# The place of the next tile's gate projection in a gated scan with a ternary FFN

**Profiler page.** How to read it: one execution, slowest core, us unless ns; L and a number is a source line. 1 busy time by engine, 2 the same in 40 slices (tenths; PEclk the granted TensorE clock), 3 DMA queues, 4 the chain that set the end, 5 groups by cost and what they waited for, 6 DMA issues and landing times.

```text
span 231.1 us, 3045 instructions
## 1 busy us (share of the span) xinstructions
PE 199.2 (86%) x1178; PEld 121.7 (53%) x1178; DVE 143.4 (62%) x215; ACT 137.9 (60%) x129; POOL 132.4 (57%) x117
## 2 busy tenths in 40 slices
PE   6589958587069997999999999999999999948994
PEld 4455422132059483444369864444798544416883
DVE  3897999999995299959919768344253162620022
ACT  2167961458980199867597945666975366481000
POOL 1582728999989980287299803773950046755000
PEclk9889995999859999999999999999999999995899
DMA  6789596400136804900080158001702300000014
GB/s 206 230 296 262 169 171 195 87 0 0 31 64 122 151 3 154 209 1 3 19 162 0 48 161 157 3 0 37 144 3 75 106 3 0 0 0 0 3 45 136
DMA packets 44197, 19.99 MB, mean 86 GB/s; under 512 B 33796, under 2 KB 43928, under 8 KB 44184
## 3 DMA queue, kind: packets, MB, share of 16 engines
q1 hardware_dynamic: 43728, 19.40, 34.0%
q10 hardware_dynamic: 456, 0.40, 0.6%
HBM read 7.22 MB, written 4.19 MB: 49 GB/s over the span
## 4 chain that ended last, share of the span: by engine, by line
PE 64%; DVE 14%; ACT 6%; POOL 6%; issue 5%; DMA 2%; ACTq 0%; SPq 0%; DVEq 0%; POOLq 0%
PE slot L533 23%; PE slot L615 22%; PE slot L600 14%; PE slot L610 4%; DVE bn L688 3%; POOL zn L323 2%; DVE xn L712 2%; DMA rows<-in_L_attn_X_dram 2%; POOL rsqrts L310 2%; POOL g_lo L364 2%; ACT gelu L481 2%; ACT g_hi L464 2%; DVE halves L692 1%; DVE state L820 1%; DVE halves L694 1%
## 5 line engine op out<-in xcount | busy, mean ns | idle before, releaser
L364 POOL TENSOR_TENSOR g_lo<-gelu,g_hi 128x1024 f16<-128x1024 f32 x32 | 67.6, 2131 | 58.9 <-ACT g_hi L464 58.9
L481 ACT ACTIVATE gelu<-slot,par 128x1024 f32<-128x1024 f32 x32 | 35.5, 1113 | 44.3 <-PE slot L600 42.9
L600 PE MATMUL slot<-x_hi,w1T 128*128 128x512 f16 x128 | 39.5, 391 | 10.2 <-DVE state L810 3.9
L600 PE MATMUL slot<-x_lo,w1T 128*128 128x512 f16 x128 | 39.4, 391 | 0.0
L464 ACT CAST g_hi<-gelu 128x1024 f16<-128x1024 f32 x32 | 32.8, 1040 | 0.0
L615 PE MATMUL slot<-w2T,g_hi 128*128 128x256 f16 x256 | 31.8, 287 | 0.0
L835 DVE TENSOR_TENSOR rows<-slot,rows 128x512 f32<-128x512 f32 x16 | 10.8, 689 | 32.9 <-PE slot L615 32.9
L615 PEld LDWEIGHTS slot<-w2T,g_hi 128*128 128x128 f16 x256 | 26.5, 103 | 4.1
L615 PE MATMUL slot<-w2T,g_lo 128*128 128x256 f16 x256 | 28.6, 273 | 0.0
L615 PEld LDWEIGHTS slot<-w2T,g_lo 128*128 128x128 f16 x256 | 25.0, 98 | 3.1
L600 PEld LDWEIGHTS slot<-x_hi,w1T 128*128 128x128 f16 x128 | 12.3, 100 | 27.1 <-issue 7.9
(11 more groups left out here) (83 smaller groups left out, 250.8 us busy)
## 6 DMA issues: line engine op xcount, KB each, us to landing
out_dram<-rows SPq DMA_DIRECT2D x16, 256.0 KB, 2.1
rows<-in_L_attn_X_dram SPq DMA_DIRECT2D x3, 1024.0 KB, 6.2
rows<-in_L_attn_X_dram SPq DMA_DIRECT2D x4, 256.0 KB, 4.3
g_hi<-in_L_ffn_W_dram SPq DMA_DIRECT2D x1, 1024.0 KB, 5.7
gate<-in_L_ffn_W_dram SPq DMA_DIRECT2D x1, 1024.0 KB, 5.1
gelu<-in_L_attn_Wa_dram ACTq DMA_DIRECT2D x1, 256.0 KB, 3.8
gelu<-in_L_attn_Wb_dram SPq DMA_DIRECT2D x1, 256.0 KB, 6.0
gelu<-in_L_attn_Wc_dram SPq DMA_DIRECT2D x1, 256.0 KB, 6.1
```

Source lines behind the costliest of these rows:

```text
L364: nc.gpsimd.tensor_tensor(g_lo[:, f, :], gelu[:, f % G_BUFFERS, :], g_hi[:, f, :], ALU.subtract).then_inc(g_lo_done, 1)
L481: nc.scalar.activation(gelu[:, f % G_BUFFERS, :], up_slot(t, f)[:], ACT.Gelu, bias=par[:, B1 + f:B1 + f + 1], scale=1.0 / ROW_SCALE).then_ ...
L600: mm = nc.tensor.matmul(dst[:, c], w1T[:, f, k, :], xs[:, half_subs(half), k, :], start=(k == 0 and n == 0), stop=(k == KB - 1 and n == 1))
```

**Old kernel.**

| what | value |
|---|---|
| median of 3 runs | 231.66 us (231.63 to 234.93) |
| the profiled execution | 232.92 us, span 231.1 us |
| busy: PE, DVE, ACT, POOL | 199.2, 143.4, 137.9, 132.4 us |
| chain of waits by engine | PE 64%, DVE 14%, ACT 6%, POOL 6%, issue 5%, DMA 2% |
| PE busy, 91 to 135 us (tile 1 and its end) | 43.50 of 44.00 us |
| PE busy, 135 to 180 us (tile 2 and its end) | 45.00 of 45.00 us |
| mean granted TensorE clock | 0.948 of full speed |

**Task.**

```python
xn = layernorm(x)
# gated scan, on a second layernorm of xn
Z  = layernorm(xn) * gamma + beta
A  = sigmoid(Z @ Wa.T + ba)
P  = cumprod(A, axis=1)
S  = cumsum((Z @ Wb.T + bb) / (P + 1e-8), axis=1)
attn = (Z @ Wc.T + bc) * P * (h0 + S) + xn
# FFN, weights rounded to -1, 0, 1
ffn = gelu(xn @ ternary(W1).T + b1) @ ternary(W2).T + b2
out = x + attn + ffn
```

**Patch.** In every tile that has a next one, `project_gates(t + 1)` stands between the `g_hi` part and the `g_lo` part of the down projection.

```diff
                         elif f == 5:
                             project_in(t, 1)
                             project_read(t, 1)
-                if 1 <= t < TILES - 1:
-                    project_gates(t + 1)
                 pe.wait_ge(mixed_done, KB * t + 2)
                 if t == 0:
                     pe.wait_ge(w2_turned, 16 * KB)
 ...
                         pe.wait_ge(g_hi_done, FB * t + f + 1)
                         for s in range(h * HSUBS, (h + 1) * HSUBS):
                             down(s, f, g_hi)
-                if t == 0:
-                    project_gates(1)
+                if t + 1 < TILES:
+                    project_gates(t + 1)
                 pe.wait_ge(g_lo_done, FB * t + FB)
                 for s in range(SUBS):
                     for f in range(FB):
```

**Predicted.** TensorE was taken to bound the kernel where the change acts. Tile 1 loses 7.3 - 0.5 + 1.56 = 8.4 us and tile 2 4.35 + 2.96 = 7.3, together 15.7, so 247.3 us, range 242.5 to 250.5.

**After the run.** Slower: a run takes 5.8% more time than it did.

The changed kernel takes 246.17 us, the median of 4 runs (245.37 to 247.19), against 232.3 us before on the same chip (four runs, with one more than ahead of the prediction): a ratio of 1.0577 over all runs, 95% interval 1.0481 to 1.0673. It is slower by 13.9 us. The profiled execution took 245.84 us, its span is 244.1 us, 13.0 more than the span before.

The account below looks back on a forecast made before the run.

Parts of the forecast that it names:

- The wait that tile 3, the last, has in the kernel before will appear in tiles 1 and 2, at its length: Ahead of the down projection in tiles 1 and 2: TensorE waits for ScalarE's mixed state, 4.35 us a tile.
- The clock will fall behind the hole, at 2.96 us a tile: First half of the high part, tiles 1 and 2: clock at 0.50, so 7.33 us against 4.37, 2.96 more.
- a clock kept up: Behind the wait in tiles 1 and 2: the clock does not fall, and the kernel takes 241.4 us.
- Tile 1 will end as tile 0 does: End of tile 1: decay scans and norm run ahead of the output sums on VectorE, ending 1.56 us behind the low part.
- Only the output sums will carry the late gate into the next tile: End of tile 1: the next up projection waits for VectorE's output sums, 1.56 us, the only such wait counted.
- The sum: Whole kernel: tile 1 loses 8.4 us, tile 2 7.3, tiles 0 and 3 keep their order; 15.7 us, so 247.3 us.
- The way to the other side: End of the up projection: ScalarE has the mixed state ready, 0.50 us is saved, 231.2 us; chance of faster 0.01.

**Why the prediction was right in its mechanism, and where its sizes were off.**

The prediction was 247.3 us with a range of 242.5 to 250.5, slower; the kernel took 246.17 us, against 232.3 before. The total is nearer than the rise: 15.7 us were forecast on top of 231.66, and 13.9 measured on top of 232.3, so part of the nearness is luck with the base.

The main cause is the hole that the gate's matmuls used to fill. Ahead of the down projection TensorE waits for a scaled scan state that ScalarE makes behind two gelus and the casts of the last FFN blocks. In the kernel before the next gate was projected in that stretch in tiles 1 and 2; moved behind the high part, the gate's matmuls cost the same 5.18 us as before, and TensorE stands 4.35 us in each of the two tiles, 8.7 of the 13.0 us by which the span grew. The next largest part is the clock behind these holes, 1.37 + 2.57 = 3.9 us.

Point by point:

- *The wait that tile 3, the last, has in the kernel before will appear in tiles 1 and 2, at its length.* It did, 4.35 us in both. Moving the state ahead of one gelu and two casts on ScalarE cut the holes to 2.91 and 1.46 us and the time from 246.17 to 239.89 us; the same move in the kernel before, whose gate fills the stretch, changed nothing (ratio 0.9999, 0.9959 to 1.004). With the gate moved in tile 2 alone the kernel took 239.72 us, against 233.06 for the runs of before beside it: about half of the whole price.
- *The clock will fall behind the hole, at 2.96 us a tile.* It fell to 0.50, the 1.2 GHz level, in both tiles; this term was sized too high. It was taken from one row, tile 3 of one execution, and measured 1.37 us in tile 1 and 2.57 in tile 2; tile 3 itself went from 2.96 to 1.72 with the same hole. The same trace of before held a second such row: behind the 7.76 us for which tile 0 waits, the clock cost 1.36 us. With the mean of the two rows the forecast rise would have been 14.1 us and not 15.7. With 18 matmuls whose result nothing uses in the hole the granted clock stayed at 1.00, the first half of the high part took 4.42 us in both tiles, and the kernel 242.93 us, 9.9 above the runs of before beside it; the prediction had 241.4 for a clock kept up, 9.7 above its base. The Trainium skill, "TensorE: Matmul & The Clock Gate", Part 1, names two states of the clock, 1.2 and 2.4 GHz, and says that the same kernel shows different counts of slow matmuls at its start from run to run. The trace agrees on the levels, 0.50 and 1.00, and varies likewise in mid-kernel, with costs from 1.37 to 2.96 us behind holes of one length.
- *Tile 1 will end as tile 0 does, 1.56 us behind the low part, for VectorE's order of decay scans, norm and output sums.* The mechanism was right, the term too high: 0.92 us. The norm ahead of the sums took 2.65 us there and 3.29 in tile 0, and those 0.64 us are the whole difference; in tile 0 of the changed kernel a norm of 2.82 us went with a wait of 1.09.
- *Only the output sums will carry the late gate into the next tile: the sum had no other wait for it.* That held. The gate's sigmoid starts 17.3 and 18.5 us behind the last up block in tiles 1 and 2, where it started 5.6 behind it, and the logarithms and the next tile's first gelu come later with it. Yet TensorE has no other wait at the start of tile 2 beyond 0.1 us ahead of its third up block, and none at the start of tile 3. With the holes made shorter by moving the state and the gate left late, the wait at the start of tile 2 stayed at 0.91 us.
- *The sum.* Tile 1 was put at 8.4 us and measured 6.3, tile 2 at 7.3 and measured 7.2. Tile 2 is nearer than its terms: the clock was put 0.4 too high there, and 0.3 us of matmul drain and a later up block were not in the sum. Tile 3 was taken as unchanged and gave 1.2 back by its clock; the stretch ahead of tile 1, with the same instructions, came out 0.7 longer, mostly by the clock in tile 0. That makes 13.0.

The way to the other side, that ScalarE would have the state ready in time, did not come up: ScalarE was busy 4.33 of the 4.35 us of the hole.

**What to carry to other kernels.**

Before moving work out of a busy stretch, look for the same stretch somewhere in the trace without that work: here the last tile, which has no next gate, showed the hole and its clock in advance. Independent matmuls belong where the engine would otherwise wait for another; behind a part that has all its inputs they fill nothing. Take the clock's price behind a hole as a spread (1.4 to 3.0 us here) and not from one row; read every hole that the trace has.

**What was not expected of the hardware.**

The norm of the tile after next on VectorE, eight instructions on 128 x 256 float32, takes 4.59 us in tile 1 of the kernel before and 2.65 us in the changed one. Rows of the timeline of VectorE before:

```profile
125.08 4.59 DVE L712 TENSOR_SCALAR xn<-rows,minus_mean,rsqrts 128x256 f32<-128x256 f32 x8
```

and after:

```profile
137.68 2.65 DVE L710 TENSOR_SCALAR xn<-rows,minus_mean,rsqrts 128x256 f32<-128x256 f32 x8
```

In the windows GpSimd is busy throughout the first (4.70 of 4.70 us, 125.0 to 129.7) and not at all in the second (0.00 of 2.80 us, 137.6 to 140.4), since the late gate moved the norm behind GpSimd's work. In tile 0 before, where GpSimd works through a part of it (1.54 of 3.30 us), it takes 3.29. No run changed the code of tile 0, and its norm goes with the stretch of GpSimd's work beside it: 2.82 us with 0.41 us of it in the changed kernel, and 2.65 in the two runs with the state moved earlier, in which GpSimd had ended before the norm began. The Trainium skill, "SBUF — State Buffer", section "Who interferes with whom", says that this kind of instruction can take an SBUF port pair that VectorE shares with GpSimd; the durations agree with that, and no run took GpSimd's work away by itself.
